# New orders of work on all engines for the eight attention tiles ahead of a recurrence, with row differences on GpSimd and weights scaled by ScalarE

### What is the reference?

```python
# tok: x (8, 512, 64, 2); ecg = x[..., 0], pcg = x[..., 1]; four attentions, two of them scaled by alpha and gamma
ecg_out = attn(ecg w4, pcg w5, pcg w6) + alpha * attn(ecg w1, ecg w2, ecg w3)
pcg_out = attn(pcg w10, ecg w11, ecg w12) + gamma * attn(pcg w7, pcg w8, pcg w9)
h = concatenate([ecg_out, pcg_out], -1)                       # (8, 512, 128)

# attn block: y = layernorm(h); x_norm = ln(y, norm_g, norm_b)
xin = einsum('bsd,hd->sbh', x_norm, W_in)
def res_step(prev, xt):                                       # 512 steps, one after the other
    new = LEAK * tanh(xt + prev @ W_res.T) + (1 - LEAK) * prev
    return new, new
_, res_states = scan(res_step, h0, xin)
reservoir_out = readout(res_states)                           # layernorm, matmul, gelu
# a second, linear recurrence gives ssm_out = readout(ssm_states)
gate = sigmoid(y @ W_gate.T + b_gate)
h = h + reservoir_out * gate + ssm_out * (1 - gate)
h = h + ffn(layernorm(h))                                     # a rule on few columns of the row
```

### Which lines change?

The orders of TensorE, VectorE, ScalarE and GpSimd for the first eight tiles are written anew. A tile's head sums and moments move on VectorE from the end of its own round into the next round, and its gate input into the one after that, so that work on three tiles stands in one round. On GpSimd the root of the preceding tile's moments stands behind the first of the four `prob_lo` pieces instead of behind all four of its own tile. `prob_hi` is made ahead of `prob`, with a semaphore of its own for `prob` (`wide_ready`). The row difference of tiles 0 to 6 goes from one VectorE operation to two GpSimd operations; the scaling of `carry_id`, `carry_id_top`, `res_hi`, `in_t` and `ro_s` goes from VectorE to ScalarE; the last two `prob_lo` pieces of the eighth tile go from GpSimd to VectorE. The small chains of scale factors are cut into single steps among other work (`later_scales` and `bounds`, the same arithmetic, each step waiting for the one before by semaphore). Some of the filler matmuls (`keep_clock`) get other places and numbers.

```diff
@@ -507,7 +512,7 @@
                                 ).then_inc(sc_root, 1)
 
             def low_part(j, a):
-                pool.wait_ge(prob_ready, j * NA + a + 1)
+                pool.wait_ge(wide_ready, j * NA + a + 1)
                 if j > 0:
                     pool.wait_ge(pv_done, (j - 1) * NA + a + 1)
...
                                 ).then_inc(gscale_ready, 1)
+
+            def difference(j):
+                b, q = j % B, j // B
+                now, before = (xn[:, b, 1 + q * P - back:1 + q * P - back + P] for back in range(2))
+                dst = xd[:, :].rearrange("p (q t b) -> p q t b", q=2, b=B)[:, q % 2, :, b]
+                pool.wait_ge(xn_ready, j + 1)
+                g.tensor_scalar(dst, before, -KEEP, None, ALU.mult).then_inc(xd_kept, 1)
+                pool.wait_ge(xd_kept, j + 1)
+                g.tensor_tensor(dst, dst, now, ALU.add).then_inc(xd_ready, 1)
 
             def work(p, j):
...
             root(1, B, 2)
             mixes()
-            for j in range(AHEAD - 1):
-                for a in range(NA):
-                    low_part(j, a)
-                norm_root(j)
-                gate_scale(j)
+            for j in range(AHEAD - 2):
+                low_part(j, 0)
+                if j > 0:
+                    norm_root(j - 1)
+                low_part(j, 1)
+                low_part(j, 2)
+                low_part(j, 3)
+                if j > 0:
+                    gate_scale(j - 1)
+                    difference(j - 1)
+            low_part(AHEAD - 2, 0)
+            norm_root(AHEAD - 3)
+            low_part(AHEAD - 2, 1)
+            gate_scale(AHEAD - 3)
+            difference(AHEAD - 3)
+            norm_root(AHEAD - 2)
+            gate_scale(AHEAD - 2)
             for i in range(FIRST_DECAY):
                 for p in range(STEPS):
                     tiles_at(work, p, i + AHEAD)
...
                 if j > 0:
                     act.wait_ge(prob_lo_ready, (j - 1) * NA + a + 1)
-                a_.activation(prob[:, a, :], X[a], ACT.Exp, scale=e_of[j % B])
+                one = a_.activation(prob[:, a, :], X[a], ACT.Exp, scale=e_of[j % B])
+                if j < AHEAD - 1:
+                    one.then_inc(wide_ready, 1)
 
             def high_part(j, a):
+                if a == 0:
+                    act.wait_ge(turned_ready, j + 1)
                 if j > 0:
                     act.wait_ge(pv_done, (j - 1) * NA + a + 1)
...
                 a_.activation(gate_all[:, j, :], gate_pre[:, :], ACT.Tanh, scale=0.5).then_inc(gate_ready, 1)
+
+            def readout_gains():
+                act.wait_ge(bound_step, 10)
+                for m in range(NH):
+                    last = a_.activation(ro_s[:, m, :], ro_raw[:, m, :], ACT.Copy, scale=setup[:, 26 + m:27 + m])
+                last.then_inc(ro_scaled, 1)
+
+            def carry_ids():
+                act.wait_ge(bound_step, 9)
+                a_.activation(carry_id[:, :], ident[:, :], ACT.Copy, scale=setup[:, 25:26])
+                a_.activation(carry_id_top[:, :], ident[:, :], ACT.Copy, scale=setup[:, 25:26])
+
+            def weights_high():
+                a_.activation(res_hi[:, :, :].rearrange("p k m -> p (k m)"), res_raw, ACT.Copy, scale=setup[:, 6:7]).then_inc(hi_made, 1)
+
+            def weights_in():
+                a_.activation(in_t[:, :], in_raw, ACT.Copy, scale=setup[:, 8:9]).then_inc(wt_ready, 1)
 
...
             evacuate(0, 2)
             evacuate(0, 3)
             for j in range(AHEAD - 1):
+                if j > 0:
+                    heads(j - 1)
+                high_part(j, 0)
                 weights_of(j, 0)
-                weights_of(j, 1)
-                high_part(j, 0)
                 if j == 0:
                     evacuate(1, 0)
                 high_part(j, 1)
+                if 0 < j < B - 1:
+                    evacuate(j + 1, 2)
+                weights_of(j, 1)
                 if j == 0:
                     evacuate(1, 1)
+                elif j < B - 1:
+                    evacuate(j + 1, 3)
+                high_part(j, 2)
                 weights_of(j, 2)
-                if j + 1 < B:
-                    evacuate(j + 1, 2)
-                high_part(j, 2)
+                if j == 0:
+                    evacuate(1, 2)
+                high_part(j, 3)
+                if j == 0:
+                    evacuate(1, 3)
                 weights_of(j, 3)
-                if j > 0:
-                    hat_taken(j - 1)
-                if j + 1 < B:
-                    evacuate(j + 1, 3)
-                high_part(j, 3)
                 if j + 1 < B:
                     take_scale(j + 1)
                 if j > 0:
-                    gate_tanh(j - 1)
+                    hat_taken(j - 1)
+                if j == 3:
+                    readout_gains()
+                if j == 4:
+                    carry_ids()
+                if j == 5:
+                    weights_high()
+                if j == 6:
+                    weights_in()
                 if j + 2 < B:
                     evacuate(j + 2, 0)
+                if j > 1:
+                    gate_tanh(j - 2)
+                if j + 2 < B:
                     evacuate(j + 2, 1)
-                heads(j)
+            heads(AHEAD - 2)
             for p in range(8, STEPS):
                 work(p, AHEAD - 1)
-                if p == 13:
-                    gate_tanh(AHEAD - 2)
+                if p == 11:
+                    gate_tanh(AHEAD - 3)
 
...
                     scan(t, i, i % REGIONS)
                     move_states(t, i - 1)
+                    if (t, i) == (1, 0):
+                        gate_tanh(AHEAD - 2)
                     if t == 5 and i < AHEAD - 1:
...
 
+            def later_scales(k):
+                at = slice(1, B)
+                if k == 0:
+                    dve.wait_ge(sc_root, 2)
...
 
+            def later_scales(k):
+                at = slice(1, B)
+                if k == 0:
+                    dve.wait_ge(sc_root, 2)
+                else:
+                    dve.wait_ge(scale_step, k)
...
+            def bounds(k):
+                if k == 0:
+                    dve.wait_ge(bounds_taken, 1)
+                else:
+                    dve.wait_ge(bound_step, k)
+                if k == 0:
+                    one = v.tensor_tensor(setup[:, 22:23], setup[:, 20:21], setup[:, 21:22], ALU.mult)
...
-            def weights_high():
-                v.tensor_scalar(carry_id[:, :], ident[:, :], setup[:, 25:26], None, ALU.mult)
-                v.tensor_scalar(carry_id_top[:, :], ident[:, :], setup[:, 25:26], None, ALU.mult)
-                v.tensor_scalar(res_hi_flat, res_raw, setup[:, 6:7], None, ALU.mult).then_inc(hi_made, 1)
...
             def low_part(j, a):
-                dve.wait_ge(prob_ready, j * NA + a + 1)
+                if j < AHEAD - 1:
+                    dve.wait_ge(wide_ready, j * NA + a + 1)
+                else:
+                    dve.wait_ge(prob_ready, j * NA + a + 1)
                 dve.wait_ge(pv_done, (j - 1) * NA + a + 1)
-                v.tensor_tensor(prob_lo[:, a, :], prob[:, a, :], prob_hi[:, a, :], ALU.subtract).then_inc(prob_lo_ready, 1)
+                third, fourth = (j, a) == (AHEAD - 2, 2), (j, a) == (AHEAD - 2, 3)
+                if fourth:
+                    dve.wait_ge(prob_lo_ready, j * NA + 2)
+                v.tensor_tensor(prob_lo[:, a, :], prob[:, a, :], prob_hi[:, a, :], ALU.subtract
+                                ).then_inc(third_low if third else prob_lo_ready, 2 if fourth else 1)
 
...
+            squared_scales(1, B, 1)
             top_of(0, 1)
-            squared_scales(1, B, 1)
             top_of(0, 2)
             top_of(0, 3)
             shift(0)
             shift_rest(0)
             take_bounds()
+            later_scales(0)
             queries(0)
+            later_scales(1)
             stack(0, 2)
-            scales(1, B, 1)
+            later_scales(2)
             stack(0, 3)
+            later_scales(3)
+            later_scales(4)
+            later_scales(5)
             stack(1, 0)
-            for j in range(AHEAD - 1):
-                if j + 1 < B:
-                    stack(j + 1, 1)
+            for j in range(AHEAD - 2):
+                stack(j + 1, 1)
+                if j > 0:
+                    head_sums(j - 1)
+                if j > 1:
+                    gate_in(j - 2)
+                if j > 0:
+                    moments(j - 1)
+                stack(j + 1, 2)
+                top_of(j + 1, 0)
+                if j == 1:
+                    bounds(0)
+                if j == 2:
+                    bounds(4)
+                if j == 3:
+                    bounds(8)
+                top_of(j + 1, 1)
                 if j > 0:
                     hat(j - 1)
+                if j == 1:
+                    bounds(1)
                 if j == 2:
-                    reach_of_sum()
+                    bounds(5)
                 if j == 3:
```

(222 more changed lines are left out.)

### What does the profiler show before the change?

How to read it: one execution, slowest core, us unless ns; L and a number is a source line. 1 busy time by engine, 2 the same in 40 slices (tenths; PEclk the granted TensorE clock), 3 DMA queues, 4 the chain that set the end, 5 groups by cost and what they waited for, 6 DMA issues and landing times.

```text
span 600.0 us, 28940 instructions
## 1 busy us (share of the span) xinstructions
PE 560.9 (93%) x11372; PEld 459.8 (77%) x11372; DVE 514.1 (86%) x2287; ACT 448.4 (75%) x2297; POOL 202.8 (34%) x430
## 2 busy tenths in 40 slices
PE   7888888899999999999999999999999999999973
PEld 2455455688888888888888888888798888998862
DVE  6789997799888889899999999999778888889975
ACT  4677685588888888787888777777768677787764
POOL 2446456011111101110111111011100689898886
PEclk9999999999999999999999999999999999999997
DMA  6000000000000000000000000000000300000001
GB/s 223 2 2 1 2 1 2 3 4 4 4 3 4 3 4 3 3 4 4 4 4 4 4 4 4 4 3 4 3 3 2 78 16 21 16 20 16 21 15 31
DMA packets 8631, 8.33 MB, mean 14 GB/s; under 512 B 944, under 2 KB 7088, under 8 KB 8496
## 3 DMA queue, kind: packets, MB, share of 16 engines
q1 hardware_dynamic: 8208, 5.51, 3.3%
q10 hardware_dynamic: 288, 0.99, 0.5%
HBM read 3.35 MB, written 2.10 MB: 9 GB/s over the span
## 4 chain that ended last, share of the span: by engine, by line
PE 61%; POOL 24%; issue 9%; ACT 2%; DVE 1%; DMA 1%; POOLq 0%; SPq 0%
PE PS L1571 20%; PE PS L1621 14%; POOL prob_lo L513 4%; POOL r_dev L581 4%; PE PS L1592 4%; PE PS L1582 3%; POOL ln_small L591 3%; PE PS L1523 2%; PE PS L1530 2%; PE PS L1524 2%; PE PS L1586 2%; PE PS L1578 2%; POOL k L604 2%; PE PS L1498 2%; POOL ln_small L595 2%
## 5 line engine op out<-in xcount | busy, mean ns | idle before, releaser
L702 ACT ACTIVATE y<-PS 128x16 f16<-128x16 f32 x512 | 94.4, 184 | 101.2 <-PE PS L1586 94.0
L1621 PE MATMUL PS<-ballast,ident 128*128 128x440 f16 (+7 forms) x614 | 135.8, 295 | 0.0
L1571 PE MATMUL PS<-y_lo,res_hi 128*128 128x8 f16 x2048 | 127.4, 168 | 3.4 <-DVE y_lo L1129 2.0
L1571 PE MATMUL PS<-y,res_hi 128*128 128x8 f16 x2048 | 127.4, 168 | 0.8 <-ACT y L702 0.7
L1129 DVE TENSOR_TENSOR y_lo<-y_body,y 128x16 f16<-128x16 f32 x496 | 90.4, 182 | 42.2 <-ACT y_body L705 35.0
L1571 PEld LDWEIGHTS PS<-y,res_hi 128*128 128x128 f16 x2048 | 96.3, 96 | 39.4 <-ACT y L702 19.2
L1571 PE MATMUL PS<-y,res_lo 128*128 128x8 f16 x2048 | 123.4, 166 | 0.0
L518 POOL TENSOR_TENSOR small<-small,minus_half 128x2 f32<-128x2 f32 x32 | 25.2, 786 | 286.1 <-DVE y_lo L1129 250.6
L707 ACT ACTIVATE kp<-PS 128x16 f32<-128x16 f32 x512 | 97.5, 190 | 0.0
L1011 DVE TENSOR_REDUCE top<-PS 128x1 f32<-128x512 f32 x128 | 87.1, 685 | 5.0 <-PE PS L1498 4.9
L1571 PEld LDWEIGHTS PS<-y_lo,res_hi 128*128 128x128 f16 x2048 | 86.3, 96 | 6.5 <-DVE y_lo L1129 4.8
(11 more groups left out here) (242 smaller groups left out, 1498.0 us busy)
## 6 DMA issues: line engine op xcount, KB each, us to landing
ys<-in_x SPq DMA_DIRECT2D x8, 256.0 KB, 8.3
out<-gate_all SPq DMA_DIRECT2D x24, 64.0 KB, 1.5
mats<-in_mats ACTq DMA_DIRECT2D x1, 709.0 KB, 5.3
last<-h_all SPq DMA_DIRECT2D x4, 128.0 KB, 2.7
last<-gate_all SPq DMA_DIRECT2D x4, 128.0 KB, 2.6
out<-last SPq DMA_DIRECT2D x16, 32.0 KB, 1.9
rows<-in_rows ACTq DMA_DIRECT2D x1, 257.5 KB, 7.6
wall<-in_wall SPq DMA_DIRECT2D x1, 256.0 KB, 5.1
```

The costliest lines, as they stand in the source:

```text
L702: a_.activation(y16[:, :].rearrange("p (m b) -> p m b", m=NH), pre, ACT.Tanh, scale=back).then_inc(y16_ready, 1)
L1571: t_.matmul(dst[:, m, :], wts[:, k, m * P:m * P + P], st[:, k * B:k * B + B], start=False, stop=False, skip_group_check=True)
L1621: t_.matmul(at[:, 0:size], ident16[:, :], ballast[:, 0:size], start=False, stop=True, skip_group_check=True)
```

### What were the times without the change?

| | before |
|---|---|
| median of 3 runs | 602.36 us (602.32 to 602.47) |
| profiled execution | 601.77 us |
| its span, first to last instruction | 600.0 us |
| mean granted TensorE clock | 0.992 |
| PE, PEld busy | 560.9 us (93%), 459.8 us (77%) |
| DVE, ACT busy | 514.1 us (86%), 448.4 us (75%) |
| POOL busy | 202.8 us (34%) |

### What did the forecast say?

It took the recurrence's start as bound by a ring through all engines, GpSimd's root and low parts in it, at 10.2 us a round. 7 plus 3 less 1 us gave 9 us: 593.4 us, between 588.5 and 599.0 us.

### Did it help?

Change in run time: -1.5%.

| | before | after |
|---|---|---|
| median | 602.41 us (602.32 to 602.48) | 593.22 us (593.12 to 594.11) |
| span of the profiled execution | 600.0 us | 591.4 us |
| mean granted TensorE clock | 0.992 | 0.993 |
| DVE busy, POOL busy | 514.1 us, 202.8 us | 513.6 us, 209.7 us |

The ratio is 0.9847, with a 95% interval of 0.9822 to 0.9872: 9.2 us faster. Nearly all of it lies ahead of the recurrence. VectorE's first low state (`y_lo`, made in the recurrence's first step) comes at 104.69 us instead of 112.92 us, 8.2 us earlier, and the span is 8.6 us shorter.

A forecast was written before the change was run, and what follows sets the result against it.

The forecast's parts named there:

- a ring through GpSimd's root and low parts (`prob_lo`): Ahead of the recurrence: root, next tile's four low parts, TensorE's weighing, VectorE's inverted sums, new moments, next root; 10.2 us a round.
- VectorE lay beside this ring: Before the change, VectorE was taken as nearly full beside the chain of root and low parts: 9.2 us a round.
- The size of a round: First eight tiles: a round falls to an estimated 9.2 us; seven rounds at 1.0 us less give 7 us.
- The 10.2 us: Round length before the change, from four rounds between the roots at 65.97 and 106.79 us.
- the forecast's 8.5 us: VectorE work left in a round once the row difference and the scaling of weights are moved off it.
- Three us less behind the last queries: Ninth tile's queries to first low state, 8.15 us before: 3 us off by moments and fewer filler matmuls moved ahead.
- One us given back in the last round: Last round ahead of the recurrence: 1 us lost, an estimate, for the two low parts that VectorE gets.
- the gain reaches the end: The 9 us won ahead of the recurrence shows in the whole time, because the 512 steps follow directly.
- The three terms: 7 us from seven rounds, 3 us behind the ninth tile's queries, 1 us given back in the last round; 9 us together.
- the forecast's 0.73 us: The row difference's share of VectorE's 9.2 us a round before the change, to be taken off VectorE.

### Why was the prediction right in its time and wrong in parts of its account?

The kernel got 9.2 us faster, 602.41 to 593.22 us; 593.4 us had been forecast. Two halves of nearly equal size make the gain, the new orders of work and the work moved off VectorE, and neither does it alone. Cut at the moments at which a tile's queries are ready (a round runs from one tile's to the next one's), the stretch ahead of the recurrence lost 6.4 us in its first seven rounds (75.70 to 69.29 us), gained 2.1 us in the last round (8.96 to 11.04 us), and lost 3.0 us between the last queries and the first step (8.15 to 5.14 us); the first queries came 0.9 us earlier, mostly scatter. With the new orders alone, all the work left on VectorE, the seven rounds took 72.84 us, 2.9 us less. With the row differences and scalings moved alone, in the old orders, they took 72.02 us, 3.7 us less. The two add up to 6.6 us, and both together gave 6.4 us. The orders alone also made the last round 2.0 us longer and the stretch behind it 3.0 us shorter, so 3.8 us of the gain are theirs and 3.7 us the moved work's.

- **That a ring through GpSimd's root and low parts (`prob_lo`) paced the rounds** was right as far as it goes. Before, the chain of waits ran from the root of the moments through the four low parts and back to the next root; after, GpSimd releases nothing in it, and a steady round is 8.97 us. With the root alone put back behind the four low parts, and TensorE's clock held at 1.00 by fillers, the rounds took 80.90 instead of 69.29 us, and the kernel 605.44 us. That is slower than before: in each of six rounds VectorE sat idle 2.7 to 2.9 us for the root ahead of `x_hat`. It shows how much the new orders hang on the root's place, not what the old ring cost. That the 2.9 us of the new orders come from opening the ring is read from the chains; the orders hold other changes too, and they were not tried apart.
- **That VectorE lay beside this ring, nearly full, but with no part in it,** was wrong. If so, moving work off VectorE in the old orders would have given nothing; it gave 3.7 us in the rounds, 1.7 us by the row differences and 2.0 us by the scalings. The stretch that the chain showed as "issue" behind the low parts, 5.09 us in one round, was counted as a piece of the ring with no engine's load in it; VectorE's queue was inside it. In the timeline of before, a round earlier, the low parts end at 61.39 us. TensorE's projection ahead of the last low part's weighing then waits for a stacking (`keep`) on VectorE, which stood behind the row difference (`xd`) and the scale factors:

```profile
57.96 3.43 POOL L513 TENSOR_TENSOR prob_lo<-prob,prob_hi 128x512 f16<-128x512 f32 x3
...
59.76 0.71 DVE L1087 SCALAR_TENSOR_TENSOR xd<-xn 128x128 f32<-128x128 f32 x1
...
61.23 0.75 DVE L910 SCALAR_TENSOR_TENSOR keep<-PS,sc,keep 128x512 f16<-128x512 f32 x1
...
62.04 1.13 PE L1459 MATMUL PS<-ys,wall 128*128 128x512 f32 x2 [0.30 <-DVE keep L910]
...
63.00 0.28 PE L1530 MATMUL PS<-keep,prob_lo 128*128 128x66 f16 x4
```

In the round of the 5.09 us three scalings of weights stood there too, and the same projection waited 1.21 us:

```profile
70.08 0.87 DVE L1087 SCALAR_TENSOR_TENSOR xd<-xn 128x128 f32<-128x128 f32 x1
...
72.46 0.74 DVE L910 SCALAR_TENSOR_TENSOR keep<-PS,sc,keep 128x512 f16<-128x512 f32 x1
...
73.25 1.12 PE L1459 MATMUL PS<-ys,wall 128*128 128x512 f32 x2 [1.21 <-DVE keep L910]
```

With the row differences and scalings moved alone that projection ran at 71.86 us without a wait, and the stretch took 4.06 us.

- **The size of a round, 9.2 us after the change, 7 us over seven rounds,** was nearly right as a difference: 6.4 us over the seven, and 8.97 us in the steady rounds. Both levels were too low: the seven rounds took 10.8 us each in the mean before, not 10.2 us, and 9.9 us after, as the first four are longer than the steady ones. The 10.2 us was a mean of four stretches from root to root, of which the last, 8.96 us (97.83 to 106.79 us), belongs to the last round. VectorE's work in a steady round came out near the forecast's 8.5 us, with 8.58 us busy, but partly by luck: `x_hat` took 1.20 us in it, against 0.35 us before, which the forecast did not count. The forecast counted both halves in one sum, so the wrong step changed the reason for the gain, not its size.
- **Three us less behind the last queries** came as forecast, 3.0 us. TensorE's order and fewer fillers give 1.26 us of it: with the old order put back there the stretch took 6.40 us. The other 1.75 us were not tried; the traces show `x_hat` of the eighth tile 0.13 us behind the last queries (99.68 and 99.55 us), where it was 2.76 us (107.53 and 104.77 us), which fits the forecast's reason, the moments moved ahead.
- **One us given back in the last round** was mis-sized: 2.1 us. The new orders alone show nearly the same, 10.99 us, and the moved work alone 9.02 us, so the orders cause it. VectorE's timeline of the last round shows the two low parts (1.30 us), the remainders of the weights (`res_lo`, 1.46 us), the readout rows (0.76 us), and head sums and moments of two tiles instead of one; which of them weighs most was not tried.
- **That the gain reaches the end** held: 8.2 us at the first step, 8.6 us in the span. That the time came within 0.2 us of the forecast is partly luck. The three terms gave 6.4 + 3.0 - 2.1 = 7.3 us instead of 9 us; 0.9 us of earlier first queries, 0.4 us behind the first step and the scatter of the medians made up the rest.

### What carries over to other kernels?

A stretch in a chain of waits with no named releaser is not fixed time: look there for an engine's queue, in its timeline, before calling that engine off the path. When a ring between engines and a full engine set the pace together, opening the ring and relieving the engine each give a part, and it takes both to have the whole. If a reorder makes TensorE wait, read the granted clock of the stretch behind the wait before judging the reorder by its time.

### What did the runs show of the hardware?

Two VectorE operations that read and write SBUF alone, `x_hat` and the row difference, took far longer when they met GpSimd's low parts (`prob_lo`). `x_hat`, 128x128, in the groups by form over 25 to 100 us, first in the kernel after, then with GpSimd's root put back behind the four low parts, where `x_hat` waits for the root and so comes when the low parts are done (busy us, mean ns):

```profile
L1162 DVE TENSOR_SCALAR x_hat<-h_all,mean_var,small 128x128 f32<-128x128 f32 x8 | 8.0, 995 | 0.0
```

```profile
L1162 DVE TENSOR_SCALAR x_hat<-h_all,mean_var,small 128x128 f32<-128x128 f32 x5 | 1.7, 346 | 14.1 <-POOL small L523 14.1
```

In a steady round of the kernel after, `x_hat` ran 1.20 us from 75.67 us, beside this row of low parts:

```profile
74.33 3.56 POOL L518 TENSOR_TENSOR prob_lo<-prob,prob_hi 128x512 f16<-128x512 f32 x3
```

The row difference behaves alike. With the new orders alone and the row difference on VectorE, VectorE's timeline and GpSimd's:

```profile
64.72 1.19 DVE L1158 SCALAR_TENSOR_TENSOR xd<-xn 128x128 f32<-128x128 f32 x1
```

```profile
64.50 1.16 POOL L518 TENSOR_TENSOR prob_lo<-prob,prob_hi 128x512 f16<-128x512 f32 x1 [3.27 <-ACT prob L670]
```

It ends at 65.91 us, 0.25 us behind the low part's end at 65.66 us; in the kernel before, with GpSimd idle, the eighth tile's row difference took 0.39 us (at 108.95 us). The other seven there took 0.70 to 0.89 us, all beside low parts, so the forecast's 0.73 us held such a wait already. VectorE's maxima from PSUM stayed at 0.68 us beside low parts (two in 1.36 us from 74.39 us after the change). The Trainium skill, page "SBUF — State Buffer", sections "Who interferes with whom" and "Summary: rules for kernel authors", says that a VectorE instruction with two SBUF inputs contends with a GpSimd instruction that reads SBUF, and that the later one to issue waits until the other ends; the two rows on the row difference agree in the main: the row difference ends behind the low part, though by less than its 0.39 us alone. So the new orders put `x_hat` where it loses 0.65 us in the mean (995 against 346 ns), in the chain of the rounds, a price that the forecast did not see.

With the root put back behind the four low parts the granted clock fell from 1.00 to 0.50 behind a wait of TensorE of 2.05 us for `x_hat`, and TensorE's work then ran at the lower level, 1.2 of 2.4 GHz, for some 6 us of the round; 18 filler matmuls of 256 columns in the wait kept it at 1.00 and took 8 us off the kernel (613.46 to 605.44 us).
